# Routing on VectorE divided among twenty quarter blocks of the shared expert; shared weights loaded behind the first normalisation

### Which function is being tuned?

```python
x = x + 0.5 * ffn(layernorm(x))
x = x + attention(layernorm(x))          # causal, one head of 128
x = x + 0.5 * ffn(layernorm(x))          # the same weights as the first ffn

def ffn(tokens):                         # 2048 x 1024 on each core
    scores = sigmoid(tokens @ router_weight.T)           # 32 experts
    sfc = scores + router_bias
    # four groups of 8 experts: the sum of each group's two best scores picks two groups,
    # and the four best experts of those two groups are taken
    topk_idx = ...
    w = scores[topk_idx] / sum(scores[topk_idx]) * 2.5
    mixed = sum_k w_k * expert_k(tokens)                 # silu(gate) * up, then down; I = 512
    shared = (silu(tokens @ sg.T) * (tokens @ su.T)) @ sd.T      # inner size 1024
    return mixed + shared
```

### What was edited?

`dve_select`, `dve_weigh` and `dve_place` are cut into nine functions, with the same instructions in the same order; `dve_route_step` calls one of them (or two tiles of one-hot rows) ahead of the product of each of the first twenty quarter blocks, q = 0 to 19. TensorE's ranking matmuls move from behind block 0 to behind block 1, its one-hot row matmuls to q = 12 to 19, and the slot lists to behind the first block of the second half. In the first invocation the loads of the shared weights are issued behind the constants, once 14 tiles are normalised; the wait for all of x is gone from GpSimd.

```diff
@@ pe_shared
-                    if a == 0 and nt in (1, 2):
-                        for t in range(8 * nt - 8 + 2 * c, 8 * nt - 6 + 2 * c):
+                    q = IC * (NNT * a + nt) + c
+                    if 12 <= q < 20:
+                        for t in range(2 * q - 24, 2 * q - 22):
                             pe_rows(te, inv, t)
...
-                if a == 0 and nt == 0:
+                if a == 0 and nt == 1:
                     pe_rank(te, inv)
@@ new function
+    def dve_route_step(v, dv, inv, q):
+        if q == 0:
+            dve_select_groups(v, dv, inv)
+        elif q == 1:
+            dve_select_best(v, dv)
+        elif q == 3:
+            dve_select_index(v, dv)
+        elif q == 4:
+            dve_select_mask(v, dv)
+        elif q == 5:
+            dve_weigh_pick(v, dv)
+        elif q == 6:
+            dve_weigh_norm(v, dv)
+        elif q == 8:
+            dve_place_offsets(v, dv, inv)
+        elif q == 9:
+            dve_place_tokens(v, dv)
+        elif q == 10:
+            dve_place_split(v, dv)
+        elif 12 <= q < 20:
+            for t in range(2 * q - 24, 2 * q - 22):
+                dve_onehot(v, dv, inv, t)
@@ dve_shared
                 for c in range(IC):
                     i = IC * blk_ + c
-                    if a == 0 and nt in (1, 2):
-                        for t in range(8 * nt - 8 + 2 * c, 8 * nt - 6 + 2 * c):
-                            dve_onehot(v, dv, inv, t)
+                    dve_route_step(v, dv, inv, IC * (NNT * a + nt) + c)
...
-                if a == 0 and nt == 0:
-                    dve_weigh(v, dv, inv)
-                    dve_place(v, dv, inv)
-                elif a == 0 and nt == 2:
+                if a == 1 and nt == 0:
                     dve_slots(v, dv, inv)
@@ dve_program
             dve_ln(v, dv, 2 * inv)
-            dve_select(v, dv, inv)
             dve_shared(v, dv, inv)
@@ pool_setup
         g.dma_start(out=rwT[:, :], in_=rw_in).then_inc(S["s_rw"], 16)
-        g.wait_ge(S["s_x3"], 16)
-        for a in range(2):
-            g.dma_start(out=wT_sb[2 * a][:, :], in_=wsh_in[a]).then_inc(S[f"w_sh{a}"], 16)
         n = Tick(S["s_pool"])
@@ pool_program
         pool_setup(g)
+        g.wait_ge(S["ln_x"], TT - 2)
+        for a in range(2):
+            g.dma_start(out=wT_sb[2 * a][:, :], in_=wsh_in[a]).then_inc(S[f"w_sh{a}"], 16)
```

More of the change, by code:

```diff
@@ L504, in dve_ln, with dve_select_groups @@
                                        op1=ALU.mult).then_inc(S["ln_sc"], 1)
-    def dve_select(v, dv, inv):
+    def dve_select_groups(v, dv, inv):
         sfc3 = sfc.rearrange("p (g j) -> p g j", j=8)
@@ L536, in dve_select, with dve_select_best @@
         v.wait_ge(dv.sem, k)
+    def dve_select_best(v, dv):
+        sfc3 = sfc.rearrange("p (g j) -> p g j", j=8)
+        rt1_3 = rt1.rearrange("p (g j) -> p g j", j=8)
+        m1, m2, cnt, gs = (g_[:, :] for g_ in gsm)
+        v.wait_ge(dv.sem, dv.n)
         gs3 = gs.rearrange("p (t g) -> p t g", g=4)
@@ L563, in dve_select, with dve_select_index @@
             k = dv(v.max(out=mx8[:, 8 * t:8 * (t + 1)], in_=rt1[:, 32 * t:32 * (t + 1)]))
-        v.wait_ge(dv.sem, k)
+    def dve_select_index(v, dv):
+        v.wait_ge(dv.sem, dv.n)
         for t in range(TT):
@@ L576, in dve_select, with dve_select_mask @@
             in1=e4f[:, :].unsqueeze(2).broadcast_to([128, 4 * TT, 32]), op=ALU.is_equal))
-        v.wait_ge(dv.sem, k)
+    def dve_select_mask(v, dv):
+        v.wait_ge(dv.sem, dv.n)
         with nc.allow_low_precision(reason="sums of 0 and 1 up to 4 are exact"):
@@ L581, in dve_select, with dve_weigh_pick @@
                             axis=AX.X, op=ALU.add).then_inc(S["rt_sel"], 1)
-    def dve_weigh(v, dv, inv):
+    def dve_weigh_pick(v, dv):
         oh4 = oh.rearrange("p (t k e) -> p t k e", k=4, e=32)
@@ L586, in dve_weigh, with dve_weigh_norm @@
         sc4 = scores.rearrange("p (t e) -> p t e", e=32).unsqueeze(2)
+        v.wait_ge(dv.sem, dv.n)
         k = dv(v.tensor_tensor(out=prod4, in0=oh4, in1=sc4.broadcast_to([128, TT, 4, 32]),
                                op=ALU.mult))
-        v.wait_ge(dv.sem, k)
+    def dve_weigh_norm(v, dv):
+        v.wait_ge(dv.sem, dv.n)
         k = dv(v.tensor_reduce(out=w4a[:, :], in_=prod.rearrange("p (c e) -> p c e", e=32),
@@ L606, in dve_weigh, with dve_place_offsets @@
             op0=ALU.mult, op1=ALU.mult))
-    def dve_place(v, dv, inv):
+    def dve_place_offsets(v, dv, inv):
         v.wait_ge(S["rt_rk"], inv + 1)
@@ L634, in dve_place, with dve_place_tokens @@
             in1=ntf[:, :].unsqueeze(1).broadcast_to([128, TT, 32]), op=ALU.add))
-        v.wait_ge(dv.sem, k)
+    def dve_place_tokens(v, dv):
+        v.wait_ge(dv.sem, dv.n)
         k = dv(v.tensor_tensor(
@@ L643, in dve_place, with dve_place_split @@
                                axis=AX.X, op=ALU.add))
-        v.wait_ge(dv.sem, k)
+    def dve_place_split(v, dv):
+        v.wait_ge(dv.sem, dv.n)
         k = dv(v.tensor_copy(out=dst4i[:, :], in_=dstf[:, :]))
```

### What did one profiled run look like?

One profiled execution on the slowest core, in us unless ns is written; L12 is line 12 of the kernel. 1 busy time (PEld: TensorE's weight loads), 2 busy tenths in 40 slices (PEclk: granted clock), 3 DMA queues, 4 the chain that ended last, 5 costly groups with the idle time before them and its releaser, 6 DMA issues.

```text
span 2714.9 us, 30485 instructions; the slowest of 8 cores (2612.6 to 2714.9 us)
## 1 busy us (share of the span) xinstructions
PE 1767.1 (65%) x9739; PEld 839.2 (31%) x9739; DVE 918.6 (34%) x1599; ACT 526.3 (19%) x846; POOL 792.3 (29%) x800
## 2 busy tenths in 40 slices
PE   0478956666888977623475689676567876877600
PEld 0233323333444433311223233333233433433300
DVE  1575311111222222158647763211112211222166
ACT  0500111111222222113235001111112211222100
POOL 2001034434555544310000010344245544554200
PEclk9989988888998988866775799888789888988855
DMA  9202389999988999977601013799998679989698
GB/s 207 73 1 49 56 150 185 199 202 191 205 173 169 192 196 198 181 217 265 152 8 55 1 35 67 160 185 200 193 183 183 129 152 169 173 161 192 166 305 295
DMA packets 128360, 425.88 MB, mean 157 GB/s; under 512 B 60609, under 2 KB 60737, under 8 KB 110034
## 3 DMA queue, kind: packets, MB, share of 16 engines
q0 software_dynamic: 102288, 331.66, 62.4%
q1 hardware_dynamic: 25922, 92.28, 10.1%
HBM read 1361.18 MB, written 117.44 MB: 545 GB/s over the span
## 4 chain that ended last, share of the span: by engine, by line
DMA 42%; PE 34%; DVE 13%; issue 6%; POOL 2%; ACT 1%; another core or an unknown queue 1%; DVEq 0%; SPq 0%; POOLq 0%; ACTq 0%
DMA wT<-wch,idxwi 31%; PE pa L341 7%; PE pa L350 7%; PE pb L325 5%; DMA wT<-pout_d 4%; DVE x_sb L798 4%; PE pb L287 4%; PE pa L271 3%; PE pa L261 3%; DMA xfm<-wch,idxwi 3%; DMA xln<-xln_d,rowi 3%; PE pb L302 2%; DMA x_sb<-x 1%; DVE bnscr L490 1%; PE pb L311 1%
## 5 line engine op out<-in xcount | busy, mean ns | idle before, releaser
L341 PE MATMUL pa<-wT,xgT 128*128 128x512 bf16 x1152 | 336.3, 445 | 367.4 <-DMA wT<-wch,idxwi 362.4
L771 DVE COPY hfm<-pb 128x512 bf16<-128x512 bf16 x192 | 81.6, 425 | 1059.0 <-PE pb L311 1055.1
L988 POOL DMA_INDIRECT xln<-xln_d,rowi x96 | 98.6, 1027 | 781.0 <-DVE rowi L722 475.0
L996 POOL DMA_INDIRECT wT<-wch,idxwi x288 | 286.4, 995 | 134.6 <-issue 53.0
L341 PEld LDWEIGHTS pa<-wT,xgT 128*128 128x128 bf16 x1152 | 120.1, 108 | 555.5 <-issue 477.0
L325 PE MATMUL pb<-wT,hfm 128*128 128x512 bf16 x1152 | 273.4, 380 | 21.7 <-DMA wT<-wch,idxwi 21.6
L350 PE MATMUL pa<-wT,xgT 128*128 128x512 bf16 x1152 | 285.7, 393 | 0.0
L912 ACT ACTIVATE sG<-pa 128x512 bf16<-128x512 f32 x192 | 114.6, 597 | 754.8 <-PE pa L341 754.8
L784 DVE TENSOR_TENSOR sG<-pa,sG 128x512 bf16<-128x512 f32 x192 | 132.8, 691 | 283.0 <-PE pa L350 281.6
L798 DVE SCALAR_TENSOR_TENSOR x_sb<-wT,w4a,x_sb 128x1024 f32<-128x1024 f32 x128 | 164.4, 1284 | 89.5 <-DMA wT<-pout_d 78.9
L902 ACT COPY xfm<-pb 128x512 f32<-128x512 f32 x192 | 112.3, 585 | 307.7 <-PE pb L325 295.0
(11 more groups left out here) (184 smaller groups left out, 2027.5 us busy)
## 6 DMA issues: line engine op xcount, KB each, us to landing
wT<-pout_d SPq DMA_DIRECT2D x32, 2048.0 KB, 10.5
wT<-wsh POOLq DMA_DIRECT2D x4, 3072.0 KB, 28.4
x_sb<-x SPq DMA_DIRECT2D x4, 2048.0 KB, 20.7
xln_d<-xln SPq DMA_DIRECT2D x32, 256.0 KB, 2.0
y<-x_sb SPq DMA_DIRECT2D x16, 512.0 KB, 11.7
wT<-wch,idxwi POOLq DMA_INDIRECT x288
xln<-xln_d,rowi POOLq DMA_INDIRECT x96, 21.8
xfm<-wch,idxwi POOLq DMA_INDIRECT x96
```

The lines of the kernel that those rows point to most:

```text
L341: i_ = te.matmul(pGU[k % 2][:, 0:512], xT[:, 128 * kk:128 * (kk + 1)], wL[b][:, 512 * kk:512 * (kk + 1)], start=(kk == 0), stop=(kk == KC ...
L988: g.indirect_dma_start(out=xg[b], out_offset=None, in_=xln_d, in_offset=IndirectOffsetOnAxis(rowi[:, j:j + 1], 0), bounds_check=bound["tok ...
L996: g.indirect_dma_start(out=wL[b][:, WCOL[part][0]:WCOL[part][1]], out_offset=None, in_=wch[part], in_offset=IndirectOffsetOnAxis(idxwi[:, ...
```

### What were the times without the change?

| what | value |
|---|---|
| time, median of 3 runs | 2704.4 us (2698.37 to 2721.18) |
| profiled execution: its own time | 2716.45 us |
| its span, slowest core (core 4) | 2714.9 us (cores: 2612.6 to 2714.9) |
| PE busy | 65% of the span |
| DVE / ACT / POOL busy | 34% / 19% / 29% |
| share of the chain of waits: weight gathers (DMA wT<-wch) | 31% |
| loads of the shared weights (wT<-wsh), 4 issues | median 28.4 us from issue to landing |

### What was predicted before the run?

The prediction took the kernel, where the change acts, to be bound by TensorE waiting. From 2704 us it took 60 us for both shared stages and 29 us for the start, giving 2615 us, range 2585 to 2665.

### Did it help?

Change in run time: -2.8%.

| what | before | after |
|---|---|---|
| time, median of 4 runs | 2701.39 us (2695.93 to 2721.18) | 2631.84 us (2626.50 to 2655.05) |
| ratio, 95% interval | | 0.9723 (0.9659 to 0.9787) |
| profiled execution, span of core 4 (the slowest) | 2714.9 us | 2625.0 us |
| first gate matmul | 112.5 us | 82.5 us |
| first shared stage | 231.7 us | 206.4 us |

The stages are those of core 4: a shared stage runs from the start of its first gate matmul to the start of its last down matmul, a sparse stage from there to the start of its own last down matmul. Where a later profile shows the cores of one die at a lower granted clock than the others, its stages are read from a core of the other die, which is named.

What follows compares the result with a forecast made beforehand.

Steps and rivals of the forecast that it cites:

- Both terms lie on the path: Whole kernel: 60 us from two shared stages and 29 us from the start both shorten the time; sparse stages follow weight transfers.
- The first gate near 83 us, 29 us earlier: Start: without GpSimd's wait for x, first gate matmuls start near 83 us instead of 112.5.
- the forecast 55 us: Start: the fourteenth normalised tile comes near 55 us, with the shared weights landing about 28 us after.
- 30 us per invocation in the shared stage: Shared stages: shorter TensorE waits and restarts save 30 us per invocation, 60 us for both.
- all three long waits: First shared stage: TensorE's waits for selection (13.05 us), weights and placement (13.36) and slot lists (3.37) go, 29.8 us.
- slow restarts: Shared stage: groups restarting after the waits take 3.47 to 3.58 us instead of about 1.9, some 5 us more.
- small waits: Shared stage: 4 us left for small waits once VectorE's pieces run between quarter blocks of about 6 us.
- Early loads still covered by the last three blocks: Late shared stage: the three blocks left, about 69 us, cover roughly 45 us of the two early loads' transfers.
- The rival: Early loads behind both shared stages (2 x 45 us), start gaining only 5 us: 2729 us; slower by over 1%: 0.03.

### Why was the prediction right, and which terms were mis-sized?

The kernel went from 2701.39 to 2631.84 us (ratio 0.9723, 0.9659 to 0.9787); the forecast was 2615 us, with a range of 2585 to 2665. The main cause is that TensorE reaches the end of each shared stage earlier: on the slowest core the first gate comes 30.0 us earlier, and the two shared stages are 25.3 and 23.5 us shorter (29.3, 25.7 and 24.1 us in the mean of the eight cores). On the slowest core that is 78.8 us together; the medians differ by 69.6 us and the interval of the ratio allows 57 to 92 us.

- **"Both terms lie on the path": right.** The sparse stages, which wait for weight transfers, could have taken an earlier start back. Their mean over the eight cores was 825 and 816 us before and 818 and 811 us after, so they begin earlier and do not get longer. With only the start of the first invocation changed the time fell by 1.6%, with only the routing divided by 2.0%.
- **"The first gate near 83 us, 29 us earlier": right in size (82.5 us), but the reason was only half told.** The chain ran as forecast: normalisation from 17.91 us, weights issued at 57.80, first gate at 82.46. Two errors of about 3 us cancelled in it, which is luck: the weights were issued later than the forecast 55 us, and the first load landed after 24.52 us and not 28. The forecast laid the whole loss to the constants that GpSimd wrote only once x had landed. Early constants with the weights still issued when x lands brought 6.1 us: stores of normalised tiles then waited beside the 6 MB loads, one for 40.0 us, where a store lands in 2.0 us in the median. Late weights with late constants brought 3.8 us. Only both give 30.0 us, since the loads must come early enough for the first gate and late enough for the stores. The rows add up: normalisation begins 31.15 us earlier, ScalarE waits 12.8 us less for stores (19.6 us before, 6.8 after), and the new wait for the weights gives 13.74 us back, which makes 30.2. The Trainium skill's page "DMA: Bandwidth & Descriptors", section "Issuing engines are not separate DMA queues", says that transfers of all issuing engines run on the same 16 engines and interleave; the held stores, issued by another engine than the weights, agree with that.
- **"30 us per invocation in the shared stage": mis-sized, 25.3 and 23.5 us.** The step that failed credits all three long waits (13.05 + 13.36 + 3.37 us) and about 5 us of slow restarts, and leaves 4 us of small waits. The third wait did not go: the slot lists stayed one piece and moved from the first half into the second, where TensorE waits 3.44 us for them and restarts with a group of 3.46 us. Block 0 got a new wait of 3.44 us. The forecast fitted VectorE's pieces under quarter blocks of about 6 us of TensorE work, but the gate and up matmuls of one take about 3.5 us, and the down matmuls all come at the end of the block; the piece of the selection ahead of the fourth product runs for some 5 us. All waits in the first stage fell from 41.2 to 18.0 us, which is 23.2 us; TensorE's busy time over the stage fell by another 1.6 us (187.95 to 186.32 us), against the 5 us for restarts, since slow restarts came back with the new waits.
- **The two terms were added as if each had its own waits.** The sum is not wrong by it, since it credits the wait of 13 us for the selection once; but the parts alone do not add up. In the first invocation TensorE now waits 13.74 us for the weights, and an undivided selection fits under that wait: with only the start changed the first shared stage was already down from 231.7 to 216.3 us. Its end came 43.5 us earlier with only the start changed, 26.0 us earlier with only the routing divided, and 55.3 us earlier with both, 14.2 us less than the sum. The divided selection brings nothing more there: put back in one piece in the first invocation only, it gave a stage of 201.0 to 206.8 us on cores 0 to 3, against 204.4 to 204.8. Of the divided routing, what counts most is the rest: with weights, placement, one-hot rows and slot lists back in their old places the stages grew by 18.6 and 16.0 us, and the waits at the row matmuls, behind weights and placement, from 4.3 to 17.2 us in the first.
- **"Early loads still covered by the last three blocks": right.** Two weight loads of the sparse stage start while the shared stage runs. The DMA share is 0.78 and 0.87 from 225 to 275 us and 0.00 from 275 to 290 us; the sparse stage finds its first weights in place. The rival, in which the loads fall behind the shared stage for 2729 us, did not occur.

The granted clock agrees with fewer waits. Before the change it was 0.68 from 150 to 175 us, in which TensorE was busy for 10.47 us of 25; after it is 1.00 from 112 to 215 us, busy 94.81 of 103, and 0.93 where the slot lists come in. The levels are 1.2 and 2.4 GHz, so 1.00 is the upper one throughout and the other figures mix both. The Trainium skill's page "TensorE: Matmul & The Clock Gate", part 1, section "What's actually happening", says that the gate follows how busy the array has been; these rows agree.

What stays open: 14.8 us of the profiled pair's 89.9 us lie in the first sparse stage of core 4, 822.2 us before and 807.4 after; other kernels with the same sparse code had 819 to 832 us there, so it is not counted to the change.

### What carries over to other kernels?

Two waits that can lie under each other are not two gains: ask, for each part of a change, which wait the other part already covers; a long piece can stay whole where a wait for something else hides it. A bulk load has a right time, not just an early one: issued over small stores whose buffers the chain needs, it can hold them for nearly as long as it runs (a store for 40.0 us here, with loads that landed after 42.8). When work is divided among short stages, compare each piece with the work that is beside it at that moment and not with the average, and look for the piece that was only moved; here it was the slot lists, which cost what they did before.

### What did the runs show of the hardware that was not expected?

A store of one normalised tile (256 KB) lands in 2.0 us in the median. With two loads of shared weights under way, issued by another engine, one took 40.0 us, though x had landed by then; so a separate issuing engine gave it no free way past them. Two of ScalarE's waits for stores, 25.06 and 11.82 us, fell into that time. With the loads issued 25 us later a store still took 38.9 us, but it came so late in the normalisation that ScalarE waited only 1.00 us for one beside the loads.

Groups of eight gate or up matmuls take 1.89 us in the middle of a block, and start 1.73 us apart. Right behind waits they took 2.95 to 3.57 us, after 3.4 us of waiting as well as after 13 us and more. But a wait of 3.44 us does not always have this price: ahead of the 32 down matmuls of block 0 it was followed by 10.22 us on core 4 of the changed kernel and by 7.79 us on core 0, which is what the group takes elsewhere.
